# Attention and gated FFN: the softmax sum's factor 2^12, the last stage's constants, and the order of the tail

## The diff under test

The operation of VectorE that divides the sum of the exponentials by 2^12 is gone; the inverse is taken of the plain sum. GpSimd's high part multiplies by the factor with its second scalar, which was 1.0. For VectorE's low part, ScalarE writes a scaled copy of the inverse, 128x1, once per head, ahead of its other work for the next head. The low part of the centroids and the one-hot matrix of the assignments are made in the K and V stage, not in the last group. The turn of the first finished rows comes after the third head of the last unit, not after the second. In the tail the sums, logits, hits and dense products stand in another order.

```diff
 # ScalarE
+            def scale_inverse(i, h):
+                act.wait_ge(inv_ready, i + 1)
+                nc.scalar.activation(inv_wide[:, h:h + 1], inv_total[:, h:h + 1], ACT.Copy,
+                                     scale=P_SCALE).then_inc(inv_scaled, 1)
...
                     for h in range(R):
                         i = R * u + h
+                        if past(i, 1):
+                            scale_inverse(i - 1, (h + 3) % R)
...
-                        if last_group and (tt, h) == (TT - 1, 2):
+                        if last_group and (tt, h) == (TT - 1, 3):
                             x_part(0, QTB, yT_done, 1)
...
+            logit_exponentials(2)
             x_part(3, QTB, yT_done, 4)
-            logit_exponentials(2)
 # VectorE
             def inverse(i, h):
-                scaled = held(dve, i + 1)
                 dve.wait_ge(exp_ready, i + 1)
-                nc.vector.tensor_scalar(total[:, h:h + 1], total[:, h:h + 1], 1.0 / P_SCALE, None,
-                                        ALU.mult).then_inc(total_scaled, 1)
-                dve.wait_ge(total_scaled, scaled)
                 nc.vector.reciprocal(inv_total[:, h:h + 1], total[:, h:h + 1]).then_inc(inv_ready, 1)
...
             def p_low(i, h):
+                dve.wait_ge(inv_scaled, i + 1)
                 dve.wait_ge(p_hi, i + 1)
-                nc.vector.scalar_tensor_tensor(probs[:, h, LO], ring[:, h], inv_total[:, h:h + 1], probs[:, h, HI],
+                nc.vector.scalar_tensor_tensor(probs[:, h, LO], ring[:, h], inv_wide[:, h:h + 1], probs[:, h, HI],
                                                ALU.mult, ALU.subtract).then_inc(p_lo, 1)
...
-                            if (tt, h) == (1, 1):
-                                ffn_constants()      # its three operations now stand before the second K and V loop
...
             base_rows(0)
+            add_out(UNITS - 1, TT - 1)
+            logit_maximum(2)
+            row_sums(3)
             add_product(0)
-            add_out(UNITS - 1, TT - 1)
-            row_sums(3)
+            find_hits(2)
+            y_norm(3)
+            select_queries(2)
             base_rows(1)
-            y_norm(3)
-            logit_maximum(2)
+            x_low(3, QTB, TT + 4)
             add_product(1)
-            x_low(3, QTB, TT + 4)
-            find_hits(2)
+            base_rows(2)
             logit_maximum(3)
-            select_queries(2)
-            base_rows(2)
+            add_product(2)
...
             base_rows(3)
-            add_product(2)
             take_selected(0)
+            add_product(3)
             take_selected(1)
             take_selected(2)
-            add_product(3)
             take_selected(3)
 # TensorE
-                        if last_group and (tt, h) == (TT - 1, 1):
+                        if last_group and (tt, h) == (TT - 1, 2):
                             y_turn(0)
...
             dense_product(2, range(0, 2))
+            dense_product(2, range(2, 3))
             y_turn(3)
-            dense_product(2, range(2, C))
+            dense_product(2, range(3, C))
             logits(3)
-            dense_product(3, range(0, 2))
+            dense_product(3, range(0, 3))
 # counts of the hits
-            dense_product(3, range(2, 3))
+            dense_product(3, range(3, C))
 # selection of the rows
-            dense_product(3, range(3, C))
 # GpSimd
-                nc.gpsimd.tensor_scalar(probs[:, h, HI], ring[:, h], inv_total[:, h:h + 1], 1.0,
+                nc.gpsimd.tensor_scalar(probs[:, h, HI], ring[:, h], inv_total[:, h:h + 1], P_SCALE,
                                         ALU.mult, ALU.mult).then_inc(p_hi, 1)
```

More of the change, by code:

```diff
@@ L133, in build @@
         inv_total = sb("inv_total", [P, R], F32)
+        inv_wide = sb("inv_wide", [P, R], F32)
         qk_w = sb("qk_w", [P, 4], F32)
@@ L204, in build @@
         scores_done, max_ready, exp_ready = sem("scores_done"), sem("max_ready"), sem("exp_ready")
-        total_scaled, inv_ready, p_hi, p_lo = sem("total_scaled"), sem("inv_ready"), sem("p_hi"), sem("p_lo")
+        inv_ready, inv_scaled, p_hi, p_lo = sem("inv_ready"), sem("inv_scaled"), sem("p_hi"), sem("p_lo")
         pT_landed = [[sem(f"pT_landed{b}_{h}") for h in range(R)] for b in range(2)]
@@ L756, in logit_exponentials @@
                                      accum_out=logit_sum[:, tt:tt + 1]).then_inc(logit_exp_ready, 1)
+            scale_inverse(R * UNITS - 1, R - 1)
             attn_part(UNITS - 2)
@@ L891, in first_q_low @@
                 low_part(at(LO), QTB[:], Q_SCALE * HEAD ** 0.5, at(HI)).then_inc(q_lo, 1)
+            dve.wait_ge(cen_hi, 1)
+            low_part(cen_parts[:, LO].rearrange("p c n -> p (c n)"), cen[:], W_SCALE,
+                     cen_parts[:, HI].rearrange("p c n -> p (c n)")).then_inc(cen_lo, 1)
+            dve.wait_ge(cluster_ready, 1)
+            nc.vector.tensor_copy(cluster[:], cluster_i[:]).then_inc(one_hot_ready, 1)
+            dve.wait_ge(one_hot_ready, 1)
+            nc.vector.tensor_scalar(one_hot[:], asg[:], cluster[:], None, ALU.is_equal).then_inc(one_hot_ready, 1)
             with dve.Fori(LN_TILES, T - 1) as t:
@@ L998, in group @@
                                 row_sums(1)
[L1000 to L1008, removed]
             def row_sums(tt):
@@ L1172, in _ @@
                 w_low(q_slot[0], WQ_STAGE, t - 1, wq_hi, t, wq_lo)
+            pool.wait_ge(ffn_loaded, 48)
+            nc.gpsimd.tensor_scalar(cen_parts[:, HI].rearrange("p c n -> p (c n)"), cen[:], W_SCALE, 1.0,
+                                    ALU.mult, ALU.mult).then_inc(cen_hi, 1)
             with pool.Fori(LN_TILES, T) as t:
@@ L1176, in _ @@
                 inv_rms(1, k_ss, k_eps, k_rms, HALVES * t + 1)
-            pool.wait_ge(ffn_loaded, 48)
-            nc.gpsimd.tensor_scalar(cen_parts[:, HI].rearrange("p c n -> p (c n)"), cen[:], W_SCALE, 1.0,
-                                    ALU.mult, ALU.mult).then_inc(cen_hi, 1)
             def p_high(i, g, tt, h):
```

## The program it belongs to

```python
x = x + xattn(layernorm(x), ctx)      # x: 2x256x512, ctx: 2x512x512
x = x + ffn(layernorm(x))
# xattn: 32 query heads, 8 key/value heads of 128, RMS norm on q and k
attn = softmax(q @ k.T / sqrt(128) + mask)          # per head, 256 queries x 512 keys
out  = (attn @ v) @ o_proj_w.T
# ffn: 64 centroids
hits = softmax(y @ centroids.T / 0.1) > 0.01
query_sel, cluster_sel = any(hits, axis=1), any(hits, axis=0)
out  = where(query_sel[:, None] & cluster_sel[assignments][None, :], y @ weight.T + bias, 0)
```

## The kernel as it stood

| what | value |
|---|---|
| median of 3 runs | 491.42 us (490.75 to 491.83) |
| profiled execution, its time and its span | 491.9 us, 490.0 us |
| TensorE matmul busy | 454.3 us (93%) |
| VectorE busy | 404.5 us (83%) |
| ScalarE busy | 261.5 us (53%) |
| GpSimd busy | 252.1 us (51%) |
| VectorE, low part of the probabilities, 128 operations | 106.8 us busy, 14.1 us idle before them, for GpSimd's high part |
| TensorE, output projection, 384 matmuls | 93.2 us busy, 10.4 us idle before them, mostly for VectorE |

### Profiler output for the unedited kernel

The page is one execution under the profiler, slowest core; times in us unless marked ns, Lnnn a source line. Parts: engine busy times, 40 slices in busy tenths (PEclk is TensorE's granted clock), DMA queues, the critical chain, the costliest instruction groups (busy, mean ns, idle before and its releaser), DMA issues.

```text
span 490.0 us, 8642 instructions
## 1 busy us (share of the span) xinstructions
PE 454.3 (93%) x2129; PEld 204.8 (42%) x2129; DVE 404.5 (83%) x970; ACT 261.5 (53%) x562; POOL 252.1 (51%) x326
## 2 busy tenths in 40 slices
PE   4799999998889999999999999999999999796994
PEld 1255555444334444444444444444444444333442
DVE  5976664467888999999889999989999989887687
ACT  1344453357555665666666566566665666643211
POOL 5733332236656565566666656656555665643110
PEclk9999999999989999999999999999999999988898
DMA  7961002003998998899979888888788896665302
GB/s 239 361 205 54 0 7 79 1 1 83 176 172 161 164 179 165 173 176 176 183 173 172 159 174 173 177 176 173 167 169 174 165 179 127 121 117 107 65 1 86
DMA packets 180518, 68.70 MB, mean 140 GB/s; under 512 B 167632, under 2 KB 167760, under 8 KB 180368
## 3 DMA queue, kind: packets, MB, share of 16 engines
q1 hardware_dynamic: 180496, 68.45, 66.5%
HBM read 26.22 MB, written 1.05 MB: 56 GB/s over the span
## 4 chain that ended last, share of the span: by engine, by line
DVE 37%; PE 25%; issue 21%; ACT 10%; POOL 3%; DMA 1%; DVEq 1%; ACTq 1%; POOLq 0%; SPq 0%
DVE stage L943 15%; DVE ring L938 9%; PE scores L324 7%; PE o_proj L460 4%; PE o_proj L324 4%; PE pv L324 3%; ACT stage L678 3%; ACT w_parts L600 3%; ACT attnT L690 3%; DVE w_parts L772 2%; DVE inv_total L931 2%; PE q_proj L324 2%; PE scores L428 2%; DVE acc L954 1%; DVE total L928 1%
## 5 line engine op out<-in xcount | busy, mean ns | idle before, releaser
L1190 POOL TENSOR_SCALAR stage<-ring,inv_total 128x512 f16<-128x512 f32 x128 | 96.7, 755 | 139.5 <-DVE inv_total L931 139.5
L683 ACT ACTIVATE ring<-ring,neg_max 128x512 f32<-128x512 f32 x128 | 92.3, 721 | 134.2 <-DVE neg_max L938 134.0
L943 DVE SCALAR_TENSOR_TENSOR stage<-ring,inv_total,stage 128x512 f16<-128x512 f32 x128 | 106.8, 834 | 14.1 <-POOL stage L1190 14.1
L428 PE MATMUL scores<-kT,qT 128*128 (+1 forms) x384 | 103.6, 381 | 2.1 <-DVE normed L792 2.1
L460 PE MATMUL o_proj<-w_parts,attnT 128*128 128x512 f16 x384 | 93.2, 395 | 10.4 <-DVE attnT L772 9.1
L938 DVE CUSTOM_DVE_ANT_0 ring<-scores,mask 128x512 f32<-128x512 f32 x128 | 88.0, 687 | 13.5 <-PE scores L428 8.8
L444 PE MATMUL pv<-ctx_mem,vals 128*128 128x512 f16 x384 | 93.0, 379 | 1.7 <-DMA ctx_mem<-stage 1.7
L1135 POOL TENSOR_TENSOR w_parts<-stage,w_parts 128x512 f16<-128x512 f32 (+1 forms) x68 | 78.7, 1157 | 1.0 <-issue 1.0
L460 PEld LDWEIGHTS o_proj<-w_parts,attnT 128*128 128x128 f16 x384 | 36.3, 101 | 66.6 <-DVE attnT L772 19.8
L428 PEld LDWEIGHTS scores<-kT,qT 128*128 128x128 f16 x384 | 37.6, 98 | 47.2 <-DVE normed L792 2.4
L444 PEld LDWEIGHTS pv<-ctx_mem,vals 128*128 (+1 forms) x384 | 37.4, 98 | 47.1 <-issue 2.4
(11 more groups left out here) (98 smaller groups left out, 503.1 us busy)
## 6 DMA issues: line engine op xcount, KB each, us to landing
stage<-in_wq SPq DMA_DIRECT2D x36, 256.0 KB, 3.6
stage<-in_wo SPq DMA_DIRECT2D x32, 256.0 KB, 3.7
stage<-in_wk SPq DMA_DIRECT2D x8, 256.0 KB, 6.2
ctx_mem<-stage SPq DMA_TRANSPOSE x128, 3.3
stage<-in_wv SPq DMA_DIRECT2D x4, 256.0 KB, 5.4
ring<-in_wv SPq DMA_DIRECT2D x4, 256.0 KB, 7.6
acc<-in_x SPq DMA_DIRECT2D x1, 1024.0 KB, 10.1
stage<-in_ctx SPq DMA_DIRECT2D x1, 1024.0 KB, 5.2
```

What stands on the lines that cost most here:

```text
L428: last = nc.tensor.matmul(S[h][:], qT[:, tt, a, h * P:(h + 1) * P], kT[:, s, b * TB:(b + 1) * TB, ds(g, 1), :].rearrange("p t o k -> p t ( ...
L683: nc.scalar.activation(ring[:, h], ring[:, h], ACT.Exp, bias=neg_max[:, h:h + 1], scale=-1.0, accum_out=total[:, h:h + 1]).then_inc(exp_re ...
L943: nc.vector.scalar_tensor_tensor(probs[:, h, LO], ring[:, h], inv_total[:, h:h + 1], probs[:, h, HI], ALU.mult, ALU.subtract).then_inc(p_l ...
L1190: nc.gpsimd.tensor_scalar(probs[:, h, HI], ring[:, h], inv_total[:, h:h + 1], 1.0, ALU.mult, ALU.mult).then_inc(p_hi, 1)
```

## Forecast, written ahead of the run

The prediction took a ring of VectorE and GpSimd to close each 10.64 us attention unit, with TensorE busy for 10.54. Sum: 491.4 - 3 - 4 - 1 - 0.4 = 483.0 us, between 479.0 and 487.5.

## Timing with the edit

The edit cost 0.65% of the run time.

The kernel became slower, by 0.65%: 494.95 us median (492.68 to 496.71) against 491.46 us (490.70 to 493.98), 18 runs each; the ratio is 1.0065, with an interval of 1.0048 to 1.0081. The profiled execution took 494.06 us and has a span of 492.2 us.

What follows compares the result with a forecast made beforehand.

Steps and rivals of the forecast that it cites:

- The division leaves VectorE: Attention stage: 0.15 us division off VectorE, some 0.5 us per unit with hand-overs; 0.1 us counted over 26 units, 3 us.
- ScalarE's wait in order for each inverse: Attention units: squares move behind the second head's inverse, to about 270.2; VectorE needs them near 270.7.
- The later turn: Last unit: third scores ready before VectorE asks, output projection runs in the gap; 4 us of the 5.36.
- The constants: They leave a stage in which VectorE sets the pace for one in which TensorE does: 1 us.
- The final order: Tail: one 0.7 us operation moves from behind the cluster selection, part of it spent before; 0.4 us.
- The way in which it could end slower: ScalarE's wait delays squares, attention parts 0.25 us per unit beyond the gain; last-unit clock falls: about 493 us; slower chance 0.05.

## Looking back

### Why the prediction was wrong

The main cause: in the changed kernel GpSimd's inverse root of the query norms (a power over 128x4 elements, once per unit of four heads) starts 0.13 us after VectorE's low part of the third head's probabilities, instead of 0.06 us before it, and waits for it (the low part is the fp16 remainder beside GpSimd's high part), though neither needs the other's result. It takes 1.48 us where it took 1.01, in 24 of the 25 units in the middle of the attention stage, and such a unit grows from 10.64 to 11.02 us; over the 25 units that is 9.45 us, more than the 4.6 us won in the last unit and the small gains around it. The kernel became 3.5 us slower. The cause is shown from both sides: with a useless 0.27 us operation on VectorE that put the low part behind the root again, the changed kernel took 481.88 us, 0.47 us less per unit, as much as the root had grown; with one of the four divisions taken out of the kernel before and nothing added, the root fell behind, and that kernel took 494.99 us. Within one trace of the changed kernel, the one unit whose root kept its 1.01 us lasted 10.47 us and units of the same kind 11.04.

The Trainium skill, page "SBUF — State Buffer", section "Who interferes with whom", states it as a rule: "A DVE instruction with two SBUF inputs contends with a GpSimd instruction that reads SBUF". The trace agrees: the low part reads the exponentials and the high part, both in SBUF, and a root that started 0.13 us into it ended 0.87 us after the low part's end. For VectorE's 2-port modes the same section says: "Whoever issues first gets the shared pair for the whole instruction". That this low part runs in such a mode no run here shows, and where GpSimd was first the traces have both: a low part that started 0.06 us into a root of 1.01 us took 0.74 us, as it does alone, so the root's recorded length is not all time in which VectorE is kept out; one that started 0.61 us into GpSimd's 1.16 us low part of a weight (128x512) took 1.09 us.

Point by point:

- The division leaves VectorE, which with GpSimd closes the unit (each waits for the other), and 0.1 us per unit, put at 3 us in all (26 times 0.1 is 2.6), is gained after ScalarE's waits. This is the step that failed: the unit lost 0.38 us. The durations were added up as if each stayed what it was; one of them, the root, depended on which of two independent operations came first, by a margin of 0.06 us that stood in the trace of before. Where the root kept its 1.01 us, the sum was near: 10.56 us per unit with the copies and the added operation, 0.09 us under the kernel before. The changed kernel with neither the collision nor the added operation was not measured.
- ScalarE's wait in order for each inverse moves the squares of the queries to just before VectorE needs them. This held: they ended at 273.81 us and VectorE's sum began at 273.85. What was not counted is ScalarE's high part of the attention, for which VectorE now waits 0.38 us in that unit. The copies aren't needed for these waits: over the trace they came to 3.0 us before, 12.2 us in the changed kernel and 15.2 us in the changed kernel without the copies. The copies with their waits cost at most about 0.20 us per unit, by the changed kernel without them against the one with the added operation, and without them it took 476.13 us.
- The later turn gives 4 us of the 5.36 that VectorE waited for scores in the last unit. It gave 4.6 us, with the change of the factor 2^12 and without it; the granted clock there was 1.00 instead of 0.57. This step held.
- The constants gain 1 us by leaving the last group. This step failed too. With the factor 2^12 handled as before and the rest of the change in place, the three units ahead of the last took 32.50 us, before 32.54: nothing. VectorE's busy time in the unit that the constants left fell from 9.63 to 8.61 us, but VectorE then waited 1.63 us for scores where it had waited 0.56, and the unit took 11.25 us where it took 11.31. In both the clock fell to 0.5 there, behind a wait of TensorE of 3.22 us, and 12 matmuls of the output projection took 4.44 and 4.45 us. In the whole change this clock stayed at 1.00 behind a wait of 3.06 us, the matmuls took 2.76 us and the unit 9.87. Why the clock stayed, and whether the constants would cost anything at full clock, the runs don't show.
- The final order gains 0.4 us. From the last mask operation of the attention stage to the end it was 0.32 us; this step held.
- The way in which it could end slower was named as ScalarE's wait and the clock in the last unit, at about 493 us. That the time came near this price is luck: the loss came on GpSimd, in an operation that the change doesn't touch, and the clock in the last unit was at full speed.

### What to carry to other kernels

Two operations on VectorE and GpSimd that have nothing to do with each other can still be in an order that matters; before a change that moves one of them by a tenth of a microsecond, look in the trace for pairs that start that close together, and price both orders. When a change that takes work away makes a kernel slower, compare the mean length of every group in both traces, also of those that weren't touched: here one mean, 1049 against 1289 ns, named the cause. One small operation gave the margin back here: 0.27 us more work made the unit 0.46 us shorter.

### What the runs showed of the hardware

- The division in front of the inverse cost more than its own 0.15 us. With it and the wait between the two, 48 of the 60 masks that came next without a wait for scores began 0.25 or 0.26 us after the inverse's start; without it, in the changed kernel, 55 of 61 began after 0.07 or 0.08 us. It was this shift, not the 0.15 us of the division itself, that changed the order on two engines. Not every follower pays it: behind the same pair the low part of the queries began 0.08 us after the inverse's start in 22 of 29 cases. What holds the mask back stays open.
- The collision is all or nothing: low parts that began 0.06 us after the root left it at 1.01 us, those that began 0.13 us before it made it 1.48 us. In the six traces of the document every root that began 0.04 to 0.14 us into a low part of the probabilities ended 0.86 to 0.88 us after that low part's end, so a smaller lead made it longer: 1.57 us at 0.04 us. With a lead of 0.03 us or less it took 1.01 us. The 128x1 root of the finished rows behaves the same way: in the kernel before it took 0.98 and 0.97 us where it started inside a VectorE operation with two tiles from SBUF, and 0.55 us inside one that reads one of its two from PSUM.
- In the changed kernel without ScalarE's copies a unit settles at 10.36 us, TensorE is busy for all of it, and VectorE waits 0.69 us for the scores in front of the third head's low part, which so begins 0.66 us behind the root. With the copies no such wait stands there, and the two meet in 24 of 25 units. That the wait is what kept them apart is read from the trace; no run moved it by itself.
